# Attention on TensorE: the order of scores, maxima, value blocks and K/V products over two pairs of key tiles, and an aligned loop

## The edit

On TensorE alone, the six pairs of a step are taken two by two. The order for two pairs before was scores, maximum, maximum, scores, maximum, value block, maximum. It becomes scores, maximum, maximum, scores, value block, maximum, K/V products or projection (those of all four slots), maximum. Before, these extras stood right behind the maximum of their own slot. The lists of the other engines stay as they are. The head products (`heads`) stay with the maxima. In addition TensorE's instruction address is aligned to 256 ahead of the loop.

```diff
         def fori_steps(eng, body):
 
+            if eng is nc.tensor:
+                eng.addr_align(256)
...
-                def slot(k):
+                def row_max(k):
 
                     if k < CH // 2 and is_step(s + 1):
                         max_chunk(*ahead(1), k + CH // 2, with_heads=s if k == HEADS_SLOT else None)
...
                     elif k == HEADS_SLOT:
                         heads(s)
+
+                def extra(k):
+
                     if g == NG - 1 and k == OUT_SLOT:
                         project(b)
                     if k in K_SLOTS.get(g, {}):
...
-                for j in range(PAIRS):
+                for j in range(0, PAIRS, 2):
                     score_pair(par, g, s, b, j, ahead)
-                    slot(2 * j)
-                    if j in AV_GROUPS:
-                        attend_pairs(*(ahead(-1) if j == 1 else (par, g, s, b)), AV_GROUPS[j])
-                    slot(2 * j + 1)
+                    row_max(2 * j)
+                    row_max(2 * j + 1)
+                    score_pair(par, g, s, b, j + 1, ahead)
+                    attend_pairs(*(ahead(-1) if j == 0 else (par, g, s, b)), AV_GROUPS[j + 1])
+                    row_max(2 * j + 2)
+                    for k in range(2 * j, 2 * j + 4):
+                        extra(k)
+                    row_max(2 * j + 3)
```

## The computation

```python
q = (query @ Wq.T + bq).reshape(N, Lq, HEADS, HEAD_DIM)
k = (key @ Wk.T + bk).reshape(N, Lk, HEADS, HEAD_DIM)
v = (value @ Wv.T + bv).reshape(N, Lk, HEADS, HEAD_DIM)
energy = jnp.einsum('nqhd,nkhd->nhqk', q, k) * scale
score = jax.nn.softmax(energy, axis=-1)
out = jnp.einsum('nhqk,nkhd->nqhd', score, v).reshape(N, Lq, E)
return out @ Wo.T + bo
...
x = x + _L1_xattn_ref(_layernorm(x, axis=-1), ctx_1024, ctx_1024, ...)
x = x + _L1_ffn_ref(...)
```

## Baseline

| | |
|---|---|
| median of 3 runs | 3012.32 us (3007.03 to 3013.44) |
| profiled execution | 3007.57 us |
| its span | 3005.5 us |
| mean granted clock of TensorE | 0.936 |
| busy: TensorE matmul | 2660.9 us, 89% |
| TensorE weight load | 1759.7 us, 59% |
| VectorE | 2201.1 us, 73% |
| ScalarE | 1676.1 us, 56% |
| GpSimd | 827.0 us, 28% |

### Profiler output for the unedited kernel

One profiled execution on the slowest core, in us unless ns is written; L12 is line 12 of the kernel. 1 busy time (PEld: TensorE's weight loads), 2 busy tenths in 40 slices (PEclk: granted clock), 3 DMA queues, 4 the chain that ended last, 5 costly groups with the idle time before them and its releaser, 6 DMA issues. The chain is left out here.

```text
span 3005.5 us, 64015 instructions
## 1 busy us (share of the span) xinstructions
PE 2660.9 (89%) x19818; PEld 1759.7 (59%) x19818; DVE 2201.1 (73%) x4452; ACT 1676.1 (56%) x3140; POOL 827.0 (28%) x980
## 2 busy tenths in 40 slices
PE   5965899999999946999999999798999999998698
PEld 3652555565656533666666666685555655565586
DVE  4458677777677676777777777576777777776798
ACT  2411566666666622666666676334666666665443
POOL 2001222222222101222222222352222222221577
PEclk9979899999999966999999999798999999999799
DMA  5601232232321201332332331112322322311000
GB/s 160 210 22 31 52 81 65 56 70 59 72 67 44 56 2 42 71 72 56 79 69 55 73 69 51 36 30 53 79 61 62 70 62 69 71 45 53 38 0 11
DMA packets 69860, 182.05 MB, mean 61 GB/s; under 512 B 14316, under 2 KB 41312, under 8 KB 69184
## 3 DMA queue, kind: packets, MB, share of 16 engines
q1 hardware_dynamic: 69668, 179.23, 24.1%
HBM read 71.34 MB, written 0.82 MB: 24 GB/s over the span
## 5 line engine op out<-in xcount | busy, mean ns | idle before, releaser
L886 DVE TENSOR_REDUCE attn_mx<-attn_pmax 100x1 f32<-100x484 f32 (+1 forms) x2304 | 1466.1, 656 | 493.1 <-PE attn_pmax L733 463.8
L1006 ACT ACTIVATE attn_pbuf<-attn_sc 128x800 f32<-128x800 f32 x1152 | 963.2, 837 | 316.0 <-PE attn_sc L758 297.8
L733 PE MATMUL attn_pmax<-attn_T,attn_R 96*100 96x484 f32 (+1 forms) x2304 | 983.2, 432 | 17.2 <-DVE attn_mx L886 5.9
L758 PE MATMUL attn_sc<-attn_R,attn_T 100*128 100x400 f32 (+1 forms) x2304 | 680.1, 377 | 0.3
L733 PEld LDWEIGHTS attn_pmax<-attn_T,attn_R 96*100 96x100 f32 x2304 | 385.9, 168 | 390.3 <-DVE attn_mx L886 338.2
L778 PE MATMUL attn_acc<-attn_pbuf,all_vaug 128*32 128x200 f32 x9288 | 525.7, 344 | 26.1 <-issue 24.6
L778 PEld LDWEIGHTS attn_acc<-attn_pbuf,all_vaug 128*32 128x32 f32 x9288 | 244.2, 110 | 257.9 <-issue 159.3
L758 PEld LDWEIGHTS attn_sc<-attn_R,attn_T 100*128 100x128 f32 (+1 forms) x2304 | 367.6, 187 | 32.3 <-ACT attn_pbuf L1006 8.8
L1072 POOL TENSOR_TENSOR attn_R<-attn_ms,all_mask 4x400 fp32r<-4x400 f32 x192 | 163.5, 852 | 575.6 <-ACT attn_ms L997 570.7
L1064 POOL TENSOR_TENSOR attn_hl<-attn_qb,attn_hl 32x100 fp32r<-32x100 f32 x192 | 75.5, 393 | 788.4 <-ACT attn_hl L991 788.4
L1078 POOL TENSOR_TENSOR attn_clo<-all_cT,attn_chi 128x362 fp32r<-128x362 f32 (+1 forms) x174 | 165.4, 951 | 244.2 <-ACT attn_chi L970 243.9
(11 more groups left out here) (285 smaller groups left out, 3082.9 us busy)
## 6 DMA issues: line engine op xcount, KB each, us to landing
attn_T<-attn_khi SPq DMA_DIRECT2D x384, 180.5 KB, 3.8
all_cT<-in_ctxT SPq DMA_DIRECT2D x64, 722.0 KB, 4.3
attn_T<-attn_klo SPq DMA_DIRECT2D x192, 180.5 KB, 3.9
bidaf_cN<-in_ctx SPq DMA_DIRECT2D x16, 704.0 KB
ffn_w<-in_L_fc1T SPq DMA_DIRECT2D x1, 2048.0 KB, 8.0
ffn_w<-in_L_fc2T SPq DMA_DIRECT2D x1, 2048.0 KB, 12.1
ffn_bias<-in_L_bias SPq DMA_DIRECT2D x1, 1024.0 KB
all_X<-in_x SPq DMA_DIRECT2D x1, 800.0 KB
```

The source lines that it names most:

```text
L733: nc.tensor.matmul(pmax[0:S, k % 2, 0:MC[c]], R[0:KROWS, g, h, :], T[0:KROWS, par, g, at:at + MC[c]], start=True, stop=True).then_inc(max_ ...
L758: mm = nc.tensor.matmul(sc[0:n, 2 * (j % 2) + i, 0:GQ], T[0:SROWS, par, g, t * P:t * P + n], R[0:SROWS, g, :, :].rearrange("p h s -> p (h ...
L886: dve.tensor_reduce(mx[:, sp, h, c:c + 1], pmax[0:S, k % 2, 0:MC[c]], AX.X, ALU.max)\
L1006: act.activation(pbuf[:, place(g, j), :, :], sc[:, 2 * (j % 2):2 * (j % 2) + 2, 0:GQ], ACT.Exp)\
```

## Forecast, written ahead of the run

The prediction took TensorE to set the pace in the 192 attention steps, losing time to waits for VectorE's row maxima. From 3012 us, plus 17 and minus 25, it forecast about 3005 us, range 2965 to 3045.

## Measured

New time over old: 1.0168, so slower.

The changed kernel takes 3063.76 us (3063.54 to 3064.28) against 3012.88 us of the kernel before in the same runs: ratio 1.0168, with a 95% interval of 1.0147 to 1.019, so it is 51 us slower. Its profiled span is 3061.5 us, at a mean granted clock of 0.943 against 0.936.

What follows compares the result with a forecast made beforehand.

Steps and rivals of the forecast that it cites:

- The step that failed: On ScalarE: the second exponential now waits for the K/V product but has most of a block to spare; no time counted.
- Its rival: Exponentials delayed by K/V products hold up the next scores: 0.06 us a block more, 3050 us in all; slower given 0.36.
- the 17 us: Loss at the second of two adjacent maxima, as third and fourth stand closer: 0.03 us on each of 576 blocks.
- the 25 us of gain: VectorE corrections behind a block now fall under scores and value block together: 0.15 us for each of some 170.
- The term for VectorE's queue: Waits of the maxima for VectorE's reductions and corrections: 17 us lost and 25 us gained.
- 18 us either way: Alignment at the loop turns: counted as nothing, though one microsecond on each of 18 turns would be 18 us.

## Review

### Why the prediction was wrong

The forecast was 3005 us with 0.44 for faster; 3063.8 us lies outside its range of 2965 to 3045.

**The main cause.** The new order makes each step longer, by 95 us in all: with the alignment in both kernels, the old order took 2968.5 us and the new one 3063.8 us. Most of it is ScalarE's fixed list. It copies the K/V product, then runs the second exponential, then copies the value sums that the head products (small matmuls, once in each step) read. The new order issues the K/V product after the value block, so ScalarE waits for it (346 us ahead of the V copies, before 70) and the copy of the value sums comes late. TensorE then stood still in front of the head products for 110.6 us instead of 33.7. With the copy of the value sums moved ahead of the K/V copy and the second exponential, and TensorE's list untouched, the kernel took 2994.05 us: 69.7 of the 95 us came back. They came from the three steps of four in which ScalarE has a K/V copy ahead of the value sums, 0.47 to 0.62 us each; the fourth step, which has none there, stayed at 11.13 us.

**The step that failed.** The prediction looked at ScalarE and dismissed it: the second exponential "has most of a block to spare". Whatever slack the exponential has, it isn't there for the next item in the same list, the copy of the value sums. In one step of the trace the value block ended at 610.57 us and the bank for the head products, which read that copy, was free at 612.28 us, 1.7 us later; the copy ended only at 612.78 us. The prediction put this wait at nothing: it counted what the maxima wait for and left out the head products, which had waited 107.1 us for VectorE already before the change. Its rival, K/V products that hold up ScalarE at a price of 0.06 us a block more, named the right engine, but another consumer (the next scores) and half of the size: 69.7 us over 576 blocks are 0.12 us, or 0.36 us on each of 192 steps. The rival's sum was also wrong. 0.06 us over 576 blocks are 35 us, which with the 17 us gives 3064 us, or 3039 us with the 25 us of gain kept, and not 3050. That 3064 is the measured time is luck: it counts neither the late copy of the value sums nor the 43 us that the alignment gave.

**The term for VectorE's queue.** The prediction put 17 us on the third and fourth maximum standing closer, and 25 us of gain on corrections that now fall under other work. With the value sums copied early, the new order was still 25.6 us slower than the old (2994.05 against 2968.5), where these two terms say 8 us faster. In the full turns of the loop eight steps took 88.1 us with the value sums early, against 87.4 in the aligned old order, by estimate 15 us over the 21 turns. Where no K/V product fills the gap before the fourth maximum in a whole step, the cost was larger: two steps of the last batches, which have no K/V work, took 10.26 and 10.56 us in the first attention, against 9.69 and 9.70, 0.6 to 0.9 us on three blocks. With the value block early but no product in the gap anywhere, the kernel took 3147.5 us, 0.31 us more on each block than the old order. So an early value block without a K/V product in the gap is dear, and with one it is bearable; neither half of the reordering is good alone (late K/V products alone: 3099.3 us). The gain of 25 us does not show: the loads for maxima were idle 403.3 us in the new order, 403.9 with the sums early, and 388.6 us in the aligned old one. The prediction's rival may have a part in the rest: with the sums early the loads for scores were still idle 70.7 us, against 32.0 in the aligned old order, and their waits for an exponential 24.6 against 8.8. Some of this lies under running matmuls, and no run separates it, so how the 25.6 us divide stays in part open.

**The alignment.** The prediction counted nothing and allowed 18 us either way. It was worth more: 43 us on the old order (3011.87 to 2968.5 us) and 74 us on the new one (3138.2 to 3063.8). The stall of 3.24 us and the slow stretch behind it were seen in the profile, but they weren't priced as something that could vanish whole. The prediction also took every turn to stall, and it was 12 of 18: unaligned, 12 turns stalled with the old order and 18 with the new. Aligned, none did, but TensorE then ran the padding that the alignment inserts ahead of each loop, 25.5 us in all. Adding these, an estimate for one stalled turn is 5.5 to 5.7 us ((43 + 25.5) / 12 and (74 + 25.5) / 18). Of this 2.9 to 4.6 us were standing still; in the 5 us behind a stall the mean granted clock was 0.50 to 0.66 in the five turns read, so wholly or in part at the 1.2 GHz level.

The two sides of the change are therefore +95 and, on the old order, -43 us, together +52; measured +51.

**What was right.** The wait of the second of two adjacent maxima stayed (0.35 us at one place before, 0.40 us at one after), and TensorE's work did not change (19818 matmuls in both).

### What to carry to other kernels

When work is moved later on one engine, follow it into every other engine's in-order list: ask what stands behind its consumer there, and who waits for that; the item directly behind may have slack, the one after it none. A wait for two semaphores is labelled with one of them: compare the end times of both producers before believing the label. A stall at each turn of a loop, with the slow clock behind it, deserves its own price and a run with alignment alone before an order is judged, since reordering the body also moves its addresses.

### What the runs showed of the hardware

A loop turn can be free or stall TensorE for 2.9 to 4.6 us, by where the code lies: with the alignment no turn after the first stalled, in either order. The unaligned old order had free turns in the second attention and stalls of 3.2 to 3.9 us in the first and third; its instruction queue moved 106 packets more than with alignment, 8.8 for each of 12 stalled turns, and the unaligned new order 160 more, 8.9 for each of 18. A packet is 16.4 KB (2.49 MB in 152). The Trainium skill, "Runtime: NRT & Kernel Launch", section "Instruction fetch mechanics", says that instructions are fetched in blocks of 16 KiB and that a taken branch whose target isn't in the current window of two such pages forces a fetch before execution goes on. The size of the packets agrees, and so do the stalls of the unaligned loops. The window of two doesn't: the aligned loops ran their later turns with no stall and no further packets, though a stalled turn moves 8.8 of them, which suggests a body of several pages. Here the measurement decides. Whether it is the 256 itself or only the shift by the padding that keeps the body held wasn't tried.

The aligned kernels all paid in the first turn of each loop. In the changed kernel these were 2.6, 5.1 and 17.8 us, together:

```profile
PEld attn_sc L721 <- issue: 25.5, 3, 17.8
```

It is the same in the old order with the alignment, so it doesn't belong to the order. It is the alignment's own padding: at the line of `addr_align` the trace has 339 instructions on TensorE that do nothing (NOP), which the unaligned kernels lack. The line's view for the third attention:

```profile
L618 PEldq NOP  x240: 13/13/13, 2084.4 to 2101.9; - x120
```

The three loops have 32, 67 and 240 of them, and they fill the stalls: 2.6, 5.1 and 17.8 us are 0.08, 0.08 and 0.07 us for each. So the alignment isn't free: it costs by the number of these instructions, once ahead of each loop, and here it saved more at the turns.
